# Experts of a mixture layer in single steps among the attention, PSUM banks dealt anew, routing weights spread by DMA

### Which function is being tuned?

```python
x = x + tanh(g_xattn[0]) * attention(layernorm(x), ctx_1024, ctx_1024, Wq, bq, Wk, bk, Wv, bv, Er)
x = x + tanh(g_ffn[0]) * ffn(layernorm(x), ...)

# attention: attn = (q @ k.T + skew(q @ Er.T)) / sqrt(8), causal, softmax, @ v
# ffn, over T = 2048 tokens:
scores = softmax(xt @ gate_w.T)
topk_w, topk_idx = top_k(scores, 3)
comb = zeros((T, 15)).at[arange(T)[:, None], topk_idx].add(topk_w / sum(topk_w))
h = einsum('td,efd->etf', xt, fc1_w) + fc1_b[:, None, :]
xh, g = h[..., :128], h[..., 128:]
a = gelu(g) * xh * geglu_mult[:, None, :]
y = einsum('etd,te->td', einsum('etf,edf->etd', a, fc2_w) + fc2_b[:, None, :], comb)
return y + shared_expert(xt)
```

### Which lines change?

The experts' step is split into `gate`, `up`, `gelu`, `mul`, `hi`, `lo` and `down` steps, one of each per expert, and these are dealt out in ORDER between attention steps of later batches; DMA issues get steps of their own too (`qstore`, `kstore`, `rep`, `keys`, `ctx`, `mload`, `wstore`, `wload`), and the GpSimd and VectorE preparation steps are cut finer (`mask` in eight, `rowm` and `relm` in two). The first gate product now stands after row score 10 of batch 3; before, the first expert stood after the last T step of batch 3. After the last T step stand the last experts of pair 2 and all of pair 3.

The eight PSUM banks: `st` keeps two, `rows` and `ot` go from two to one, and the experts get `gate_bank`, `up_bank` and `acc` of their own. Until the first gate product, `gate_bank` serves as the second rows bank; after the last T step, the two `st` banks serve every second expert.

The spreading matmul and its one-hot matrix are gone. The transposed routing weights are stored to DRAM once per pair, and each expert's row is loaded back to all 128 partitions, four buffers deep. Routing is done once per pair on 512 tokens, not per batch on 256, and without the split into three fp16 parts.

```diff
-        st = [bank("st0"), bank("st1")]
-        rows = [bank("rows0"), bank("rows1")]
-        ot = [bank("ot0"), bank("ot1")]
-        front, misc = bank("front"), bank("misc")
-        sc = [st[0], st[1], rows[0], rows[1]]
-        acc, spread = ot[0], [ot[1], front]
+        st, rows, ot, misc = [bank("st0"), bank("st1")], bank("rows"), bank("ot"), bank("misc")
+        gate_bank, up_bank, acc = bank("gate_bank"), bank("up_bank"), bank("acc")
+        shared = {"front": acc, "misc": misc}
...
+        def expert_banks(m):
+            if m >= DRAIN_FROM and (m - DRAIN_FROM) % 2 == 0:
+                return st
+            return gate_bank, up_bank
+
+        def rows_bank(n):
+            return gate_bank if n < DUAL_ROWS and n % 2 else rows
...
+                if name == "wstore":
+                    sp.wait_ge(combT_ready, b + 1)
+                    if b >= 2:
+                        sp.wait_ge(act_ready, E * (b - 1))
+                    sp.dma_start(comb_dram[b % 2], combT[0:E, b % 2, :]).then_inc(comb_stored, 16)
+                if name == "wload":
+                    e = step[2]
+                    n = E * b + e
+                    if e == 0:
+                        sp.wait_ge(comb_stored, 16 * (b + 1))
+                    if n >= WR:
+                        sp.wait_ge(act_ready, n - WR + 1)
+                    sp.dma_start(w_s[:, n % WR, :], comb_dram[b % 2, e].partition_broadcast(128))\
+                        .then_inc(w_loaded[n % WR], 16)
...
             def row_scores(b, j):
...
-                if n >= 2:
-                    pe.wait_ge(max_ready, n - 1)
+                if n >= (2 if n < DUAL_ROWS else 1):
+                    pe.wait_ge(max_ready, n - 1 if n < DUAL_ROWS else n)
...
-                    o = rows[n % 2][:, c * S:c * S + L]
+                    o = rows_bank(n)[:, c * S:c * S + L]
...
-            def spread_weights(i, e):
...
-                mm(spread[e % 2][:, :], oh_s[:, e, :], comb3T[:, i % 2, :], start=True, stop=True)\
-                    .then_inc(weights_done, 1)
...
+            def up_projection(i, e, half):
+                m, r = EX * i + e, i % 2
+                to = expert_banks(m)[half]
+                before = same_banks_before(m)
...
+                if before is None:
+                    pe.wait_ge(exp_ready, NTILE * B)
+                elif before >= 0:
+                    pe.wait_ge((gelu_ready, up_read)[half], before + 1)
+                cols = slice(128 - 128 * half, 256 - 128 * half)
+                three(to[:, :], w1_h[:, e, cols], w1_l[:, e, cols], x2_h[:, r, :], x2_l[:, r, :])\
+                    .then_inc((gate_half_done, up_half_done)[half], 1)
...
-                    if e < E:
-                        own(ins)
-                        dve.wait_ge(weights_done, E * b + e + 1)
-                        ins = nc.vector.tensor_tensor(act2[:, e % 2, :], act2[:, e % 2, :], spread[e % 2][:, :],
-                                                      ALU.mult)
...
+                    if e < E:
+                        n = E * b + e
+                        dve.drain()
+                        dve.wait_ge(w_loaded[n % WR], 16 * (n // WR + 1))
+                        nc.vector.tensor_tensor(act2[:, m % 2, :], act2[:, m % 2, :], w_s[:, n % WR, :], ALU.mult)\
+                            .then_inc(act_ready, 1)
```

More of the change, by code:

```diff
@@ L25 @@
 LAG = 3
+WR = 4
 PT_ = 2 * S
@@ L46 @@
[L46 to L75, removed]
@@ L76 @@
-x2l:7 tr2:7 x2h:7 up:2:6 gate:7 up:2:7 logit:7 up:2:8 prob:7 up:2:9 up:2:10 up:2:11 up:2:12 up:2:13 up:2:14 up:2:15
-up:2:16 down:2 route:7 comb:7 combT:7 up:3:0 y:2 out:2 up:3:1 up:3:2 up:3:3 up:3:4 up:3:5 up:3:6 up:3:7 up:3:8
-up:3:9 up:3:10 up:3:11 up:3:12 up:3:13 up:3:14 up:3:15 up:3:16 down:3 out:3 y:3
+stats1:0 xnT:0 ql:0 ln1:0 tr1:0 q:0 qh:0 k:0 stats1:1 kl:0 rowm:0:0 ln1:1 ql:1 mask:0:0 kh:0 tr1:1 q:1 mask:0:1
+rowm:0:1 xnT:1 mask:0:2 relm:0:0 M:0:0 rowm:1:0 qstore:0 M:0:1 qh:1 M:0:2 kh:1 relm:0:1 mT:0 M:0:3 kstore:0 rep:0
@@ new lines @@
+mul:0:1 mask:4:0 M:3:15 tr2:2 gate:0:3 x2l:2 lo:0:2 wload:0:3 qh:5 kstore:4 up:0:2 M:4:0 relm:4:1 mtr:3 tr1:5 M:4:1
+down:0:0 mul:0:2 ctx:3 gelu:0:4 q:5 gate:0:4 down:0:1 up:0:3 lo:0:3 T:3:0 mul:0:3 mask:4:1 T:3:1 gate:0:5 M:4:2
+mask:4:2 hi:0:3 ql:5 lo:0:4 wload:0:4 mstore:3 wload:0:5 up:0:4 lo:0:5 mload:3 rowm:4:1 M:4:3 mask:4:3 lo:0:6 T:3:2
+mul:0:4 T:3:3 T:3:4 rowm:5:0 down:0:2 qstore:5 mul:0:5 gelu:0:5 mask:4:4 k:5 down:0:3 wload:0:6 keys:4 up:0:5 kh:5
+hi:0:4 mask:4:5 gelu:0:6 gate:0:6 kl:5 hi:0:5 M:4:4 up:0:6 mul:0:6 gate:0:7 gelu:0:7 T:3:5 T:3:6 mask:4:6 hi:0:6
@@ new lines @@
+M:4:5 mul:0:7 lo:0:7 up:0:7 lo:0:8 gate:0:8 T:3:7 M:4:6 down:0:4 hi:0:7 rowm:5:1 mask:4:7 T:3:8 T:3:9 up:0:8 M:4:7
+M:4:8 wload:0:7 gelu:0:8 wload:0:8 gelu:0:9 mul:0:8 T:3:10 wload:0:9 T:3:11 kstore:5 gate:0:9 lo:0:9 wload:0:10
+hi:0:8 M:4:9 down:0:5 evac:3:1 mask:5:0 up:0:9 gate:0:10 qkey:4 ln2:3 wload:0:11 M:4:10 mul:0:9 evac:3:0 PV:3:1 v:4
+M:4:11 ln1:6 otr:3:1 down:0:6 norm:3:1 M:4:12 rep:5 mask:5:1 relm:5:0 hi:0:9 PV:3:0 M:4:13 gelu:0:10 norm:3:0
+otr:3:0 down:0:7 gelu:0:11 down:0:8 lo:0:10 x2h:3 stats2:3 M:4:14 stats1:6 wload:0:12 wload:0:13 gate:0:11 mask:5:2
@@ new lines @@
+up:0:10 M:4:15 gelu:0:12 gate:0:12 wload:0:14 vs:4 mul:0:10 mstore:4 hi:0:10 x2l:3 M:5:0 tr2:3 down:0:9 mul:0:11
+up:0:11 mtr:4 mT:4 M:5:1 lg:1 gate:0:13 logit:1 lo:0:11 hi:0:11 up:0:12 gelu:0:13 xnT:6 M:5:2 tr1:6 prob:1 gate:0:14
+mul:0:12 qh:6 q:6 M:5:3 hi:0:12 up:0:13 T:4:0 ql:6 T:4:1 ctx:4 kh:6 k:6 T:4:2 stats1:7 mul:0:13 kl:6 mask:5:3
+mload:4 route:1 relm:5:1 T:4:3 M:5:4 kstore:6 T:4:4 T:4:5 qstore:6 gelu:0:14 down:0:10 v:5 hi:0:13 mask:5:4 mask:5:5
+lo:0:12 keys:5 up:0:14 down:0:11 lo:0:13 rep:6 gelu:0:15 mul:0:14 gelu:0:16 vs:5 hi:0:14 down:0:12 gate:0:15 T:4:6
@@ new lines @@
+T:4:7 gate:0:16 lo:0:14 lo:0:15 up:0:15 hi:0:15 comb:1 rowm:6:0 combT:1 wstore:1 gelu:1:0 M:5:5 mul:0:15 wload:1:0
+mask:5:6 gate:1:0 M:5:6 rowm:6:1 up:0:16 wload:1:1 wload:1:2 M:5:7 wload:1:3 mul:0:16 PV:4:1 M:5:8 T:4:8 qkey:5
+T:4:9 down:0:13 M:5:9 up:1:0 evac:4:1 mul:1:0 hi:0:16 lo:0:16 gate:1:1 M:5:10 norm:4:1 relm:6:0 wload:1:4 T:4:10
+T:4:11 otr:4:1 lo:1:0 ctx:5 up:1:1 wload:1:5 mstore:5 M:5:11 down:0:14 gelu:1:1 hi:1:0 evac:4:0 gelu:1:2 PV:4:0
+hi:1:1 mul:1:1 down:0:15 yT:0 ln1:7 M:5:12 otr:4:0 gate:1:2 mask:5:7 down:0:16 norm:4:0 M:5:13 x2h:4 mload:5
@@ new lines @@
+stats2:4 wload:1:6 y:0 M:5:14 yback:0 up:1:2 out:0 M:5:15 mT:5 tr2:4 down:1:0 x2l:4 mtr:5 gate:1:3 ln2:4 qstore:7
+mul:1:2 gelu:1:3 M:6:0 tr1:7 wload:1:7 mul:1:3 up:1:3 down:1:1 gate:1:4 ql:7 hi:1:2 xnT:7 q:7 wload:1:8 gelu:1:4
+lo:1:1 down:1:2 rowm:7:0 qh:7 mask:6:0 hi:1:3 lo:1:2 T:5:0 mul:1:4 gate:1:5 mask:6:1 up:1:4 T:5:1 kh:7 lo:1:3 keys:6
+k:7 T:5:2 T:5:3 kl:7 mask:6:2 M:6:1 gelu:1:5 lo:1:4 down:1:3 M:6:2 up:1:5 v:6 relm:6:1 hi:1:4 gelu:1:6 M:6:3
+gate:1:6 kstore:7 T:5:4 mask:6:3 hi:1:5 wload:1:9 T:5:5 mul:1:5 wload:1:10 lo:1:5 rep:7 M:6:4 mask:6:4 mul:1:6
@@ new lines @@
+up:1:6 gelu:1:7 mask:6:5 M:6:5 gate:1:7 mask:6:6 vs:6 down:1:4 M:6:6 T:5:6 M:6:7 lo:1:6 T:5:7 M:6:8 mul:1:7 up:1:7
+gelu:1:8 hi:1:6 gate:1:8 M:6:9 qkey:6 down:1:5 T:5:8 lo:1:7 T:5:9 keys:7 M:6:10 PV:5:1 lo:1:8 M:6:11 evac:5:1
+wload:1:11 up:1:8 hi:1:7 mul:1:8 M:6:12 ln2:5 T:5:10 T:5:11 otr:5:1 gelu:1:9 lo:1:9 evac:5:0 hi:1:8 gate:1:9
+norm:5:1 M:6:13 gelu:1:10 mT:6 gelu:1:11 hi:1:9 PV:5:0 relm:7:0 mask:6:7 rowm:7:1 lo:1:10 gelu:1:12 M:6:14 norm:5:0
+wload:1:12 stats2:5 otr:5:0 up:1:9 down:1:6 gate:1:10 hi:1:10 M:6:15 mstore:6 gate:1:11 mtr:6 mul:1:9 down:1:7
@@ new lines @@
+gelu:1:13 M:7:0 mul:1:10 mask:7:0 up:1:10 down:1:8 mul:1:11 gate:1:12 x2l:5 x2h:5 up:1:11 lo:1:11 hi:1:11 mask:7:1
+M:7:1 tr2:5 mul:1:12 gate:1:13 up:1:12 T:6:0 T:6:1 logit:2 gate:1:14 prob:2 gelu:1:14 down:1:9 M:7:2 lg:2 up:1:13
+hi:1:12 mul:1:13 gelu:1:15 M:7:3 T:6:2 down:1:10 mask:7:2 lo:1:12 hi:1:13 down:1:11 gate:1:15 T:6:3 gelu:1:16
+hi:1:14 route:2 up:1:14 M:7:4 lo:1:13 wload:1:13 gate:1:16 down:1:12 v:7 mul:1:14 M:7:5 gelu:2:0 mul:1:15 T:6:4
+T:6:5 up:1:15 down:1:13 vs:7 mload:6 wload:1:14 M:7:6 gate:2:0 comb:2 lo:1:14 M:7:7 relm:7:1 up:1:16 down:1:14
@@ new lines @@
+gate:2:1 mul:1:16 combT:2 wstore:2 M:7:8 T:6:6 T:6:7 wload:2:0 lo:1:15 hi:1:15 hi:1:16 qkey:7 up:2:0 wload:2:1 M:7:9
+T:6:8 PV:6:1 M:7:10 mul:2:0 evac:6:1 mask:7:3 T:6:9 otr:6:1 T:6:10 M:7:11 lo:1:16 T:6:11 wload:2:2 up:2:1 wload:2:3
+norm:6:1 gelu:2:1 lo:2:0 down:1:15 mask:7:4 M:7:12 lo:2:1 evac:6:0 PV:6:0 hi:2:0 mul:2:1 lo:2:2 M:7:13 gelu:2:2
+gate:2:2 down:1:16 up:2:2 mul:2:2 y:1 hi:2:1 mask:7:5 M:7:14 ctx:6 yT:1 gate:2:3 hi:2:2 wload:2:4 mask:7:6 gelu:2:3
+out:1 mT:7 yback:1 M:7:15 mask:7:7 gelu:2:4 otr:6:0 up:2:3 mul:2:3 mtr:7 norm:6:0 down:2:0 gelu:2:5 mul:2:4 mstore:7
@@ new lines @@
+hi:2:3 gate:2:4 up:2:4 mload:7 lo:2:3 gate:2:5 lo:2:4 wload:2:5 down:2:1 T:7:0 down:2:2 T:7:1 gate:2:6 hi:2:4
+wload:2:6 T:7:2 T:7:3 up:2:5 stats2:6 ln2:6 T:7:4 T:7:5 T:7:6 T:7:7 up:2:6 gelu:2:6 wload:2:7 lo:2:5 hi:2:5 evac:7:1
```

(79 more changed lines are left out.)

396 lines of the change are left out of this document (181 added, 215 removed).

### What did one profiled run look like?

How to read it: one execution, slowest core, us unless ns; L and a number is a source line. 1 busy time by engine, 2 the same in 40 slices (tenths; PEclk the granted TensorE clock), 3 DMA queues, 4 the chain that set the end, 5 groups by cost and what they waited for, 6 DMA issues and landing times.

```text
span 377.7 us, 8957 instructions
## 1 busy us (share of the span) xinstructions
PE 312.3 (83%) x3376; PEld 199.3 (53%) x3376; DVE 283.1 (75%) x690; ACT 191.2 (51%) x363; POOL 186.2 (49%) x185
## 2 busy tenths in 40 slices
PE   0534599866499998998798989999999999999994
PEld 0312379755377864444586944444887444334441
DVE  6483999889498898897888778885865776657651
ACT  1210118444155755567455456465666667546551
POOL 2255294920019196674758486754001654615552
PEclk9999999989599999999999899999999999999999
DMA  3359535425501150000161600010100000010000
GB/s 101 73 173 254 232 82 125 117 48 132 159 3 38 41 126 0 3 2 0 52 161 27 148 2 0 2 43 1 31 5 3 1 2 0 1 30 0 1 2 28
DMA packets 22259, 21.19 MB, mean 56 GB/s; under 512 B 7292, under 2 KB 19496, under 8 KB 21160
## 3 DMA queue, kind: packets, MB, share of 16 engines
q1 hardware_dynamic: 20792, 20.03, 20.0%
q10 hardware_dynamic: 1424, 0.59, 0.6%
HBM read 16.35 MB, written 4.26 MB: 55 GB/s over the span
## 4 chain that ended last, share of the span: by engine, by line
PE 48%; DVE 20%; DMA 10%; issue 6%; ACT 6%; DVEq 4%; SPq 3%; POOL 2%; POOLq 0%; ACTq 0%
PE ot L760 4%; PE rows L713 3%; PE st L734 3%; PE st L743 3%; PE st L690 3%; PE rows L690 3%; PE st L692 3%; PE rows L692 3%; PE st L691 3%; PE rows L691 3%; DVE work L668 3%; DVEq L488 3%; PE rows L714 3%; DMA oh_s<-in_onehot 2%; DVE negmax L612 2%
## 5 line engine op out<-in xcount | busy, mean ns | idle before, releaser
L380 POOL TENSOR_TENSOR work<-work 128x512 f16<-128x512 f32 x68 | 80.0, 1180 | 63.9 <-ACT work L405 63.8
L365 POOL TENSOR_TENSOR q_rel<-q_rep,qm_s 96x512 f16<-96x512 f16 x64 | 73.9, 1188 | 18.6 <-PE st L743 11.4
L441 ACT ACTIVATE p_s<-st 128x512 f32<-128x512 f32 x96 | 55.1, 596 | 46.4 <-PE st L743 45.8
L713 PE MATMUL rows<-er_s,q_rel 72*128 72x16 f16 (+15 forms) x256 | 47.9, 248 | 21.0 <-DVE negmax L612 15.5
L612 DVE TENSOR_REDUCE negmax<-rows 128x2 f32<-128x32 f32 (+15 forms) x128 | 52.8, 434 | 15.0 <-PE rows L714 14.2
L337 POOL TENSOR_TENSOR rstd<-var,half_s 128x2 f32<-128x2 f32 x16 | 12.4, 777 | 100.6 <-DVE var L497 100.6
L714 PE MATMUL rows<-k_h,q_row 128*128 128x16 f16 (+15 forms) x256 | 48.0, 248 | 0.0
L405 ACT CAST work<-work 128x512 f16<-128x512 f32 x68 | 41.6, 612 | 11.3 <-DVE work L674 10.1
L743 PE MATMUL st<-q_key,k_key 97*128 97x128 f16 x384 | 39.2, 225 | 8.2 <-DMA q_key<-max_dram 8.2
L734 PE MATMUL st<-q_rel,er_s 100*128 100x64 f16 x768 | 40.4, 196 | 2.2 <-ACT p_s L441 2.0
L713 PEld LDWEIGHTS rows<-er_s,q_rel 72*128 72x128 f16 x256 | 25.1, 107 | 32.4 <-DVE negmax L612 22.7
(11 more groups left out here) (121 smaller groups left out, 627.6 us busy)
## 6 DMA issues: line engine op xcount, KB each, us to landing
q_rep<-q_dram SPq DMA_DIRECT2D x8, 768.0 KB
work<-in_w1T SPq DMA_DIRECT2D x1, 2176.0 KB, 8.5
...
```

Of the source, the lines that this page charges most:

```text
L365: ins = nc.gpsimd.tensor_tensor(q_rel[0:96, b % 2, 2 * n:2 * n + 2, :].rearrange("p h (n i) -> p h n i", i=QI), q_rep[:, b % 2, 2 * n * S: ...
L380: nc.gpsimd.tensor_tensor(act_parts[:, e % LAG, 1, :], act2[:, e % 2, :], act_parts[:, e % LAG, 0, :], ALU.subtract).then_inc(act_split, 1)
L441: nc.scalar.activation(p_s[:, half + kt, m, :], st[n % 2][:, :], ACT.Exp).then_inc(exp_ready, 1)
L713: mm(o, q_rel8[:, p, 128 * blk:128 * blk + 128], er8_s[:, u:u + L], start=(c == 0), stop=False)
```

### How long did it take before?

| what | before |
|---|---|
| median of 3 runs | 379.09 us |
| the profiled execution's own time | 379.47 us |
| its span in the trace | 377.7 us |
| PE matmul busy | 312.3 us (83%) |
| VectorE (DVE) busy | 283.1 us (75%) |
| ScalarE (ACT) busy | 191.2 us (51%) |
| GpSimd (POOL) busy | 186.2 us (49%) |
| mean granted TensorE clock | 0.977 |
| DMA moved | 21.19 MB |

### Faster or slower?

Change in run time: -1.3%.

The kernel after takes 373.91 us (median of 4 runs, 372.72 to 376.45), the kernel before on the same chip 378.65 us: a ratio of 0.987, 95% interval 0.984 to 0.990. About 5 us were gained where 34 had been forecast. The execution that was profiled is the longest of the four, 376.45 us, so differences read from the traces come out some 2 us smaller than those of the medians.

What follows compares the result with a forecast made beforehand. TensorE was taken to bound the kernel from about 100 us on. The sum was 379 less 12.6 (spreading matmuls), 8.2 (wait for maxima) and about 13 net of new waits: 345 us, between 325 and 371.

Steps and rivals of the forecast that it cites:

- 21, net of new waits: TensorE's gaps in attention, filled by experts of pairs 0 to 2: 8.2 us plus about 13 net of new waits.
- The first term: Among the experts: the 60 spreading matmuls leave, at 0.21 us each worth 12.6 us of a full TensorE.
- the loss of four routings on VectorE: VectorE loses four of eight routings; claimed not to matter, as VectorE is not what bounds; no size given.
- The single rows bank: Strongest way to slower: 69 row scores after the first gate product each wait for a 434 ns reduction; +30 us, 396 us.
- 8.2 us of one wait: In attention: the one plain gap, 8.2 us of waiting for the row of maxima, to be filled by experts.
- 15 us of hidden ones: In attention: short waits between scores and their readers, hidden by busy time, estimated at 15 us.
- about 13 net of new waits: Gain of about 13 us: 15 us of short waits and a few more at the start, net of new waits.

### Why was the prediction wrong?

The forecast was 345 us, and 373.9 were measured. The direction was right, the size was not. Two terms were to take 34 us off: 12.6 for the spreading matmuls that leave, and 21, net of new waits, for waits of TensorE that experts would fill. In the profiled executions TensorE's busy time did fall, by 10.3 us (312.3 to 302.0), but its idle time rose by 7.3 (65.4 to 72.7). The main cause: TensorE was not the limit wherever experts ran, so matmuls taken away gave little; and what the dealing out needed cost about as much as the dealing out gained. Each was measured by itself in the old order: 52 of the 60 spreading matmuls left out gained 1.3 us, the weights moved from PSUM to SBUF cost 18.3, one rows bank in place of two cost 32.5. That the last two also ate the gain in the new order is argued from there and not shown: the weights in SBUF cost 12 us there at the most, and the bank could not be given back.

The first term, 12.6 us for the 60 spreading matmuls, is the step that failed in principle. It took TensorE, busy throughout in a stretch with experts alone, as full wherever experts run. With 52 of the matmuls left out of the old kernel and all else kept, the time went from 379.2 to 377.9 us, so they were worth 1.3 us and not 10.9. With experts alone the matmul did count: ScalarE did 22 expert instructions in 20 us, and not 20. From 140 to 180 us, where preparation for attention stands between the experts, VectorE was busy for 34.5 of 40 us, and without 12 of 14 spreading matmuls ScalarE got no further (40 instructions, 43 before), in an execution whose experts began 1.7 us later. That VectorE's share of an expert was part of the pace in the old order is shown by leaving out its second multiplication, the one with the routing weights, as well: 366.4 us, 11.5 less.

The prediction said that the loss of four routings on VectorE would not matter because VectorE was not the bound, and it gave no price to moving the weights from PSUM to SBUF. With both inputs in SBUF the multiplication takes 691 to 1783 ns and not 686 to 690, and GpSimd's work lengthens too. Done alone in the old kernel, with no transfers and the same matmuls, the move cost 18.3 us (396.2 against 377.9). So the exchange that the sum counted as 12.6 us gained lost 17.0 there (396.2 against 379.2). The Trainium skill has this rule, in "SBUF — State Buffer", section "Who interferes with whom": a VectorE instruction with two SBUF inputs contends with a GpSimd instruction that reads SBUF, for a port pair that only one of them can hold, and one with at most one SBUF input, outside the two-port modes, does not contend. The traces agree: before, none of the 60 multiplications was lengthened though GpSimd was at work during 57 of them, and in the changed kernel all 27 that took longer than 0.7 us began while GpSimd was at work.

The single rows bank was named as the strongest way to the slower side, at 30 us (69 row scores of 434 ns), if nothing stood between the row scores. In the old order, where little stands between, it cost 32.5 us (411.7 against 379.2). The mechanism was right, but that the size came so near is in part luck: the waits for the reduction grew by 18.9 us, and the same matmuls took 14.9 us more at a granted clock of 0.946 in place of 0.977, which the prediction had not counted. The laid-out order does put work between. From 120 to 300 us TensorE waits for the reduction 7.5 us in the changed kernel and 2.7 us before it:

```profile
PE rows L799 <- DVE negmax L696: 7.5, 11, 1.8
```

Over the whole span these waits are 25.6 us in the changed kernel, on its two lines, where they were 15.5; about half of the growth lies ahead of 120 us, for the most part with two rows banks still in use:

```profile
PE rows L799 <- DVE negmax L696: 16.8, 20, 2.1
...
PE gate_bank L799 <- DVE negmax L696: 8.8, 5, 3.9
```

The gain from filling was put at 8.2 us of one wait and 15 us of hidden ones. The one wait did close, from 8.2 to 1.6 us, but by luck: it lay between 91.6 and 99.9 us, and the changed kernel begins its first expert matmul at 113.5 us, so something among the attention's own steps closed it and no expert did. What dealing out is worth against the new banks and weights is large: with the experts gathered into blocks again, all else as changed, the kernel took 468.2 us, 94 us more, of which 41.4 us are the same matmuls at a lower granted clock (0.869 against 0.974) and the rest is idle time. But this is not counted against the old layout, where attention ran without these costs. The term of "about 13 net of new waits" set the costs of the new layout too low: alone in the old order the two that were measured come to 50.8 us. How much of them was still there in the new order to be earned back is not known.

What that leaves open. The parts do not add up, since each depends on the order around it. In the new order the weights in SBUF cost 10 to 12 us at the most, since without the whole second multiplication the changed kernel took 364.2 us; with a PSUM operand for it, and the up bank released later, it took 372.8. Apart from the order itself, no part undone in the changed kernel brought more than that. The two traces tell where the time went, as an estimate. The last softmax tile ended at 287.8 us before, with 34 experts still to come at one every 2.25 us; in the changed kernel it ended at 304.4 us with 25 to come, one every 2.39. Nine experts more are done for 16.6 us, where they had cost 20.3, so everything up to that tile gained some 4 us. Behind it nothing was gained: the experts begin sooner after the tile, but come more slowly. What holds the rest of the distance to 345 us, no run singled out.

Table switches were a suspect raised after the result, since ScalarE loads 34 tables where it loaded 10. With the gelu replaced by a function that needs no switch, the changed kernel took 374.8 us: they cost nothing here. The Trainium skill, in "ScalarE: Activation LUTs", section "Table sets: the hidden batching unit", advises to put all calls of one table set together. Here that would have saved no switch that cost time, by this run.
